# Start of a decoder layer reordered: query scale moved, bulk loads on another queue, angles first, matmuls on zeros

**Profiler page.** The page is one execution under the profiler, slowest core; times in us unless marked ns, Lnnn a source line. Parts: engine busy times, 40 slices in busy tenths (PEclk is TensorE's granted clock), DMA queues, the critical chain, the costliest instruction groups (busy, mean ns, idle before and its releaser), DMA issues.

```text
span 172.5 us, 3572 instructions; the slowest of 8 cores (165.6 to 172.5 us)
## 1 busy us (share of the span) xinstructions
PE 114.6 (66%) x1188; PEld 97.4 (56%) x1188; DVE 94.4 (55%) x191; ACT 55.1 (32%) x90; POOL 51.0 (30%) x61
## 2 busy tenths in 40 slices
PE   0099918017957698505335049779899999999960
PEld 0088905004634566504334037669689999999950
DVE  0007897257563597976399155625245763456453
ACT  0415230015222734531454071332461333032400
POOL 5602520087300254761207900001010435216202
PEclk9999995555696869985855555975999999999995
DMA  5683465784119774002301300000000000001001
GB/s 119 186 263 113 150 135 156 186 220 116 57 26 309 284 214 156 0 2 61 91 0 56 103 0 4 0 4 4 4 2 6 0 0 0 4 0 34 30 0 63
DMA packets 8834, 13.61 MB, mean 79 GB/s; under 512 B 1300, under 2 KB 7060, under 8 KB 8804
## 3 DMA queue, kind: packets, MB, share of 16 engines
q1 hardware_dynamic: 8592, 12.82, 25.9%
q0 software_dynamic: 224, 0.56, 1.3%
HBM read 10.67 MB, written 2.65 MB: 77 GB/s over the span
## 4 chain that ended last, share of the span: by engine, by line
PE 45%; DMA 23%; DVE 12%; issue 10%; ACT 4%; SPq 3%; DVEq 1%; POOL 1%; POOLq 0%; ACTq 0%
PE pv L1146 7%; DMA x_split_parts<-q 4%; DMA q_rows<-x_split_parts 4%; DMA q_rows<-s_split_parts 4%; PE chain L1031 4%; PE scores L1128 3%; DMA s_split_parts<-k 3%; DVE q L769 3%; PE max_scores L1100 3%; PE chain L1033 3%; DMA s_split_parts<-q 3%; PE chain L1032 3%; DMA probs<-in_s_wq 3%; PE max_scores L1031 3%; PE max_scores L1033 2%
## 5 line engine op out<-in xcount | busy, mean ns | idle before, releaser
L490 POOL TENSOR_TENSOR rstd<-rstd,minus_half 128x1 f32<-128x1 f32 x12 | 6.7, 557 | 64.2 <-DVE rstd L832 61.2
L602 ACT ACTIVATE probs<-scores 128x512 f32<-128x512 f32 x24 | 14.2, 597 | 22.3 <-PE scores L1128 22.0
L1146 PE MATMUL pv<-values,probs 128*64 128x64 f32 x384 | 18.7, 251 | 1.0 <-ACT probs L602 1.0
L1146 PEld LDWEIGHTS pv<-values,probs 128*64 128x64 f32 x384 | 16.6, 162 | 3.1 <-issue 2.5
L777 DVE TENSOR_REDUCE maxima<-max_scores 128x8 f32<-128x512 f32 x18 | 11.9, 687 | 6.9 <-PE max_scores L1100 6.8
L496 POOL TENSOR_TENSOR self_w_then_hidden<-s_k,self_w_then_hidden 128x512 fp32r<-128x512 f32 x7 | 9.0, 1290 | 13.1 <-ACT self_w_then_hidden L641 13.1
L769 DVE TENSOR_SCALAR q<-q_rows,small_inputs 96x2048 f16<-96x2048 f16 x10 | 8.4, 890 | 6.1 <-DMA q_rows<-x_split_parts 4.7
L473 POOL TENSOR_TENSOR rot<-rot,cos_sin 128x512 f32<-128x512 f32 x4 | 5.6, 1394 | 20.7 <-DMA cos_sin<-cos_sin_table 12.7
L1039 PE MATMUL chain<-q,probs 128*128 128x256 f32 x16 | 5.5, 507 | 8.5 <-ACT probs L645 8.5
L1128 PE MATMUL scores<-q,x_k 97*64 97x256 f16 x64 | 8.0, 342 | 4.6 <-DMA q<-maxima_t 4.6
L1123 PE MATMUL scores<-mask_k,ident_bf 128*128 128x512 bf16 x8 | 4.7, 588 | 9.1 <-DMA q<-maxima_t 9.1
(11 more groups left out here) (168 smaller groups left out, 354.7 us busy)
## 6 DMA issues: line engine op xcount, KB each, us to landing
probs<-in_late_w SPq DMA_DIRECT2D x2, 512.0 KB, 9.0
q<-in_f_wg SPq DMA_DIRECT2D x1, 1024.0 KB, 6.3
q<-in_f_wu SPq DMA_DIRECT2D x1, 1024.0 KB, 8.8
probs<-in_f_wd SPq DMA_DIRECT2D x2, 512.0 KB, 4.5
q<-in_x_T SPq DMA_DIRECT2D x2, 256.0 KB, 6.2
s_split_parts<-q SPq DMA_DIRECT2D x4, 128.0 KB
s_split_parts<-k SPq DMA_DIRECT2D x4, 128.0 KB
q_rows<-s_split_parts SPq DMA_DIRECT2D x2, 256.0 KB, 4.0
```

The lines of the kernel that those rows point to most:

```text
L602: nc.scalar.activation(PT[pr][:, bass.ts(x, 512)], psX[k % 2][:], ACT.Exp).then_inc(L.exp, 1)
L1146: last = nc.tensor.matmul(psO[pr][(h % 2) * SEQ:(h % 2 + 1) * SEQ, col:col + VW], PT[pr][:, bass.ts(h, SEQ)], vb(L, t)[:, pr, h * L.VS:h * ...
```

**Old kernel.**

- median of 3 runs: 173.02 us (172.21 to 173.71)
- the profiled execution's own time: 174.12 us
- its span, slowest core (core 3): 172.5 us (other cores 165.6 to 169.7)
- busy: TensorE matmul, VectorE, ScalarE, GpSimd: 66%, 55%, 32%, 30%
- chain that ended last: TensorE, DMA, VectorE, issue: 45%, 23%, 12%, 10%
- query weights land, table load, scaling: 6.25 us, 1.28 us, 0.63 us
- first and second group of 8 projection matmuls: 3.62 us, 1.89 us
- spread of the second half's queries (starts at 37.01 us): 2.87 us
- first exponential: starts at 42.57 us

**Computes.**

```python
def self_attn(x):
    q, k, v = proj(Wq, bq), proj(Wk, bk), proj(Wv, bv)      # 16 heads of 16
    scores = q @ k.T / math.sqrt(D)
    scores = where(causal, -inf, scores) + alibi
    return (softmax(scores) @ v) @ Wo.T + bo
def cross_attn(x, ctx, pos, ctx_pos):
    q, (k, v) = x @ Wq, split(ctx @ Wkv)                    # 32 heads of 8
    q, k = rope(q, pos), rope(k, ctx_pos)                   # cos and sin of pos * freqs
    return (softmax(q @ k.T * scale) @ v) @ Wout + bout
x = layernorm(x + self_attn(x))
x = layernorm(x + cross_attn(x, ctx_1024, fside, fside))
x = layernorm(x + (silu(x @ Wg.T) * (x @ Wu.T)) @ Wd.T)
```

**Patch.** The self-attention scale of 1/4 leaves the query weights and the query bias and goes into the columns that `spread_q` multiplies by. The first half of the late weights, the context, the biases and the tokens are issued by GpSimd instead of SyncE, or later there; the tokens once the first half's keys have been loaded. The positions get a small transfer of their own on ScalarE's queue, and the angles are made first. On SyncE the angles are stored before the first parts, and loaded behind the first shift row. TensorE runs 14 matmuls on zeros before its first projection.

```diff
+ROPE = {"rope_cols": 2, "pos": ANGLES}
+NWARM = 14
...
     @block.sync
-        load_late(0)
-        sp.dma_start(K3[C][:, :, 0:TOK], a["ctx_T"]...).then_inc(s_ctx, 16)
+        store_angles()
         move_rows(S, 0, 0)
         move_rows(S, 0, 1)
         load_rows(S, 0, 0)
         load_rows(S, 0, 1)
-        store_angles()
         move_rows(S, 1, 0)
         move_rows(S, 1, 1)
-        load_angles()
         load_rows(S, 1, 0)
         load_rows(S, 1, 1)
         shift_row(S, 0)
-        sp.dma_start(stream[:]..., a["x_tok"]...).then_inc(s_tok, 16)
+        load_angles()
         load_late(1)
...
     @block.gpsimd
-        pool.dma_start(biases[:], a["biases"]).then_inc(s_const, 16)
         nc.gpsimd.memset(minus_half[:], -0.5).then_inc(s_set, 1)
         pool.wait_ge(s_set, 1)
-        for t in range(NT):
-            zero_values(S, t)
         pool.dma_start(K3[S]..., a["s_k_rows"]...).then_inc(S.const_rows, 16)
         pool.dma_start(q3(S, 0)[S.SPLIT:S.ROWS_M], a["q_rows"]).then_inc(S.const_rows, 16)
-        pool.wait_ge(s_pack, 16)
-        nc.gpsimd.tensor_scalar(bqk[:, 0], bqk[:, 0], S.d ** -0.5, None, ALU.mult).then_inc(s_bq, 1)
+        for t in range(NT):
+            zero_values(S, t)
+        pool.wait_ge(s_x[1], 16)
+        waits_alone(pool)
+        pool.dma_start(late[0], a["late_w"][0]).then_inc(s_late[0], 16)
+        pool.dma_start(K3[C][:, :, 0:TOK], a["ctx_T"]...).then_inc(s_ctx, 16)
+        pool.dma_start(biases[:], a["biases"]).then_inc(s_const, 16)
         for t in range(NT):
             ctx_input(t)
         cw.split_low(pool, nc.gpsimd, "wk")
+        pool.wait_ge(S.kr[0], 32)
+        waits_alone(pool)
+        pool.dma_start(stream[:]..., a["x_tok"]...).then_inc(s_tok, 16)
         pool.wait_ge(S.vproj, NT)
         waits_alone(pool)
         pool.dma_start(q3(S, 1)[S.SPLIT:S.ROWS_M], a["q_rows"]).then_inc(S.const_rows, 16)
...
     @block.scalar
-        act.wait_ge(s_w["wq"], 16)
-        nc.scalar.activation(s_raw["wq"], s_raw["wq"], ACT.Copy, scale=S.d ** -0.5).then_inc(s_wq_scaled, 1)
-        act.wait_ge(s_bq, 1)
-        high(0, 0)
-        high(0, 1)
-        cw.split_high(act, "wk")
-        high(1, 0)
-        high(1, 1)
+        act.dma_start(rope_pack[:], a["rope_small"]).then_inc(s_rope, 16)
+        act.wait_ge(s_set, 1)
+        nc.scalar.activation(sin_of_half[:], minus_half[:], ACT.Sin).then_inc(s_first_sin, 1)
         act.wait_ge(s_angle, 9)
         nc.scalar.activation(angle[:, 3], angle[:, 0], ACT.Sin, scale=rope_cols[:, 1:2]).then_inc(s_sines, 1)
         nc.scalar.activation(angle[:, 2], angle[:, 2], ACT.Sin).then_inc(s_sines, 1)
+        act.wait_ge(s_pack, 16)
+        high(0, 0)
+        high(0, 1)
+        high(1, 0)
+        high(1, 1)
+        cw.split_high(act, "wk")
...
     @block.vector
-        dve.wait_ge(s_bq, 1)
+        nc.vector.memset(zeros[:], 0.0).then_inc(s_zeros, 1)
+        angles()
+        dve.wait_ge(s_pack, 16)
         low(0, 0)
         low(0, 1)
-        dve.wait_ge(s_pack, 16)
...
-        angles()
         low(1, 0)
+        low(1, 1)
         dve.wait_ge(s_const, 16)
         place_v(0)
         spread_q(S, 0)
-        low(1, 1)
         place_v(1)
...
     @block.tensor
-        pe.wait_ge(s_wq_scaled, 1)
+        pe.wait_ge(s_zeros, 1)
+        for _ in range(NWARM):
+            nc.tensor.matmul(psO[0][:], zeros[:, 0:P], zeros[:], start=True, stop=True)
         pe.wait_ge(s_x[0], 16)
+        pe.wait_ge(s_w["wq"], 16)
         project_raw(0, 0)
...
-        "s_heads": head_rows(16), "x_heads": head_rows(8),
+        "s_heads": head_rows(16) * np.float32(16 ** -0.5), "x_heads": head_rows(8),
```

More of the change, by code:

```diff
@@ L44 @@
 ANGLES = NT * TOK * 8 // P
-PACK = {"bqk": 2 * EC, "rope_cols": 2, "s_heads": 2, "x_heads": 4, "pos": ANGLES, "mask_q": SEQ, "mask_k": SEQ,
-        "ident": P}
+PACK = {"bqk": 2 * EC, "s_heads": 2, "x_heads": 4, "mask_q": SEQ, "mask_k": SEQ, "ident": P}
+ROPE = {"rope_cols": 2, "pos": ANGLES}
+NWARM = 14
 def waits_alone(eng):
@@ L213, in build @@
     pack = sb("small_inputs", [P, sum(PACK.values())], F32)
[L214 to L217, removed]
+    rope_pack = sb("rope_inputs", [P, sum(ROPE.values())], F32)
+    part = {}
+    for buf, widths in ((pack, PACK), (rope_pack, ROPE)):
+        at = 0
+        for n, width in widths.items():
+            part[n] = buf[:, at:at + width]
+            at += width
+    zeros = sb("zeros", [P, 512], BF16)
+    sin_of_half = sb("sin_of_half", [P, 1], F32)
     bqk = part["bqk"].rearrange("p (o c) -> p o c", o=2)
@@ L264, in build @@
     s_vset = sem("value_buffers_set")
-    s_bq = sem("bq_scaled")
+    s_rope = sem("rope_inputs_loaded")
+    s_zeros = sem("zeros_set")
+    s_first_sin = sem("first_sin")
     s_mask = sem("masks_cast")
-    s_wq_scaled = sem("s_wq_scaled")
     s_chi, s_clo = sem("ctx_high"), sem("ctx_low")
@@ L413, in _ @@
         sp.dma_start(s_raw["wv"], chunks(a["s_wv"])).then_inc(s_w["wv"], 16)
-        load_late(0)
-        sp.dma_start(K3[C][:, :, 0:TOK], a["ctx_T"].rearrange("p (t n) -> p t n", t=NT)).then_inc(s_ctx, 16)
+        store_angles()
         move_rows(S, 0, 0)
@@ L426, in _ @@
         shift_row(S, 0)
-        sp.dma_start(stream[:].rearrange("p t r e -> p (t r) e"), a["x_tok"].rearrange("(n p) e -> p n e", p=P))\
-            .then_inc(s_tok, 16)
+        load_angles()
         load_late(1)
@@ L506, in _ @@
         pool.dma_start(q3(S, 0)[S.SPLIT:S.ROWS_M], a["q_rows"]).then_inc(S.const_rows, 16)
-        pool.wait_ge(s_pack, 16)
-        nc.gpsimd.tensor_scalar(bqk[:, 0], bqk[:, 0], S.d ** -0.5, None, ALU.mult).then_inc(s_bq, 1)
+        for t in range(NT):
[3 more added lines that the diff above has]
+        pool.dma_start(late[0], a["late_w"][0]).then_inc(s_late[0], 16)
+        pool.dma_start(K3[C][:, :, 0:TOK], a["ctx_T"].rearrange("p (t n) -> p t n", t=NT)).then_inc(s_ctx, 16)
+        pool.dma_start(biases[:], a["biases"]).then_inc(s_const, 16)
         for t in range(NT):
@@ L511, in _ @@
         cw.split_low(pool, nc.gpsimd, "wk")
+        pool.wait_ge(S.kr[0], 32)
+        waits_alone(pool)
+        pool.dma_start(stream[:].rearrange("p t r e -> p (t r) e"), a["x_tok"].rearrange("(n p) e -> p n e", p=P))\
+            .then_inc(s_tok, 16)
         pool.wait_ge(S.vproj, NT)
@@ L877, in angles @@
             at, turns, cos, step = angle[:, 0], angle[:, 1], angle[:, 2], s_angle
-            dve.wait_ge(s_pack, 16)
+            dve.wait_ge(s_rope, 16)
             nc.vector.tensor_scalar(at, pos, rope_cols[:, 0:1], None, ALU.mult).then_inc(step, 1)
@@ L1378, in layout @@
     a["small"] = copy(np.concatenate([small[n] for n in PACK], 1))
+    a["rope_small"] = copy(np.concatenate([small[n] for n in ROPE], 1))
     start = 2.0 ** -0.5
```

**Predicted.** Up to 43 us no engine bounds, but a chain of transfers, hand-overs and waits: keys 2.7 us earlier, maxima 2.4 later, exponentials 3.8 later (46.4 instead of 42.57), the rest moving along; 176.8 us, range 173.2 to 180.5.

**Effect.** The edit cost 6.0% of the run time.

The changed kernel takes 183.71 us (median; the runs beside the kernel before have 172.84 us): the ratio is 1.060, with a 95% interval of 1.051 to 1.069. Some executions run a few per cent longer with a lower clock on one die (here one of four, 190.87 us); the ratios, and the times from here on, leave these out, so that the changed kernel stands at 183.1 us (182.5 to 184.3). The profiled execution took 183.1 us. Its slowest core spans 181.6 us, and the median core 180.0 us where it had 167.75 us before.

The account below looks back on a forecast made before the run.

Parts of the forecast that it names:

- The early gain: First projection: waits for its data alone, zeros warm the clock, group about 1.9 us instead of 3.62; key parts 2.7 us earlier.
- The keys: Loaded keys of the first self-attention half, which released the first maxima at 26.10 us: 2.7 us earlier, at 23.4 us.
- The rows: Last constant rows, on GpSimd behind keys and tokens: 5 us for the pair from 23.5; maxima at 28.5 us, 2.4 later.
- The cosine load: Behind the shift row, issued at 35.2 us: 8.4 us shrinks to about 5, landing at 40.2; product started at 35.16 before.
- The way from the product to the exponential: VectorE's product 0.7 us, spread 2.87, rotation and rounding 0.7 and 0.6, exponentials' table 1.3; exponentials start near 46.4 us.
- the rest moves along: After the first exponential, 3.8 us later than before: what follows moves along, bound as before.

**Why the prediction was right in its direction and too small.**

The main cause of the measured outcome is one small transfer that was put behind a wait. The first row maxima need the loaded keys and all three transfers of constant rows; the change lets GpSimd issue the last of those, 48 KB, only once the keys have landed, and behind the tokens. With this transfer alone put back ahead of the wait, the changed kernel takes 177.7 us instead of 183.1, 1.037 times the kernel of before instead of 1.060; put alone into the kernel of before, the late transfer makes it 177.9 us, 1.037 times its time. In the trace of the changed kernel the keys land at 27.1 us, the rows at 36.2, and the maxima begin at 36.3 instead of 26.1. That is about half of the loss; most of the rest goes with the cosine load, put behind the shift row, and some with the bulk loads.

Point by point:

- **The early gain** was forecast as 2.7 us, from the scaling that falls away, so that the first projection waits for its data alone, and from a warm first group. The size came out: the key parts' last store was on its way at 13.31 us instead of 15.88, 2.6 earlier, and the group took 1.89 us instead of 3.62. The ground held only in part, and the agreement is partly luck. The query weights, issued at 1.56 us, had landed 3.9 us later, but the 14 matmuls on zeros kept TensorE until 7.67 us, only 0.8 us ahead of the old start. An estimate from these rows: a cold group of 3.62 us from 5.5 us on would have ended near 9.1; the warm one ended at 9.56. So the zeros gave nothing here that the trace shows; no run leaves them out.
- **The keys** were to land at 23.4 us, which leaves the stores as long as before and gives no reason. This step failed. The store of the key parts took 10.02 us, not 5.60, and the keys landed at 27.1 us, later than before, when they had released the maxima at 26.1. The late weights, the context and the biases, which the change had put beside it on GpSimd's queue, account for about half of that: in the three kernels that have them there it took 9.5 to 10.0 us, in the three with them put back 7.3 to 8.2 (each on its slowest core). The rest isn't settled. The Trainium skill ("DMA: Bandwidth & Descriptors", section "Issuing engines are not separate DMA queues") says that transfers from all issuing engines run on the same 16 DMA engines and interleave; the traces agree: loads on GpSimd's queue made stores on SyncE's some 2 us longer.
- **The rows** were named as the added cost, and rightly. Their size failed: 5 us were put down for tokens and rows together behind the keys, and it was 9.2 (27.17 to 36.34 us), of which the rows' own transfer was 7.75. The ground given, that they queue behind the tokens, was the smaller part. Issued ahead of the tokens but still behind the keys they took 6.75 us and the kernel 181.2 us; issued at 21 to 22 us, ahead of the keys' landing, they took 3.7 us before the change and 4.5 in the changed kernel, which then took 177.7.
- **The cosine load** behind the shift row was forecast to take 5 us; it took 6.07. As forecast, VectorE had to have it before it could spread the second queries. What the forecast left out is what the shift row itself stands behind on SyncE, the second half's stores and loads: with the rows put back early the shift was ready at 32.7 us and its issue came at 37.8, and the cosine load behind it. So part of the loss was there whatever the rows did. With rows and bulk loads both put back, the kernel still took 1.029 times as long as before; with the cosine load ahead again as well, 173.1 us against 176.6, about 1.01 times.
- **The way from the product to the exponential** was put at 6.2 us and took 6.24, and **that the rest moves along** was right: 12.8 us later at the exponential, 12.2 us in the span, by the median core.

So the chain was named rightly, but for SyncE's order, and two terms of the sum were too small, the keys by 3.7 us and the rows behind them by 4.1; with a net 0.6 from the maxima to the cosine product this is the gap between a first exponential at 46.4 us, as forecast, and at 54.9. Both were durations read from a quiet stretch or from before, for transfers that the change puts into a crowd.

Why 48 KB takes 7 us there is shown only in part. The trace's records of single packets have the rows as six packets of 8 KB (the figures are those of each kernel's slowest core). Before the change these start 1.9 to 2.1 us after the issue. In the changed kernel they start 3.7 to 6.5 us after it, in among the tokens' 128 packets of 4 KB on the same queue; with the tokens issued half a microsecond behind them instead of ahead, 2.9 to 5.0 us after it, again among those. The DMA engines were busy for 0.68 of the time from 27.2 to 36.3 us in the changed kernel, as a mean of all 16; which of them carried the rows the records don't tell. No run issues the rows behind the keys without the tokens near them, so how much is due to the tokens and how much to the second half's stores stays open.

**What to carry to other kernels.**

When an issue is moved behind a wait, look for everything that stands after it on that queue, and ask which of it somebody waits for: here the tokens could wait, and 48 KB of constants behind them could not. A semaphore that several transfers count up is released by the last of them, so a constant that used to be early for certain becomes the bound without any change where it is used. The landing time of a small transfer is to be read where it will run, beside the traffic that will run with it, and not from the row where it runs today. And where matmuls on zeros are put in for the clock, look where they end: here they ran 2.2 us past the landing of the data.

**What was not expected of the hardware.**

- The same 48 KB of rows took 3.1 to 9.3 us to land on the slowest cores of the kernels of this study, with the same size and shape: 3.1 when issued at 20 us and 9.3 when issued at 26.7 behind the tokens and beside the cosine load.
- A cosine load of 512 KB took 4.3 to 6.4 us behind the shift row on those cores, 8.4 before the change, 11.7 when the tokens' 512 KB were issued 1.0 us ahead of it, and 12.5 when they were issued within 0.2 us of it; those then took 12.2.
- On the core shown, the 14 matmuls on zeros started 0.43 us apart (5.96 us by 14) to the end: 512 columns at the lower level of 1.2 GHz, the pace that matmuls of 512 columns have in the first maxima too, where the clock reads 0.50. The projection group right behind them took 1.89 us, as a second group did before. The granted clock of the profile reads 1.00 in both stretches, 1.90 to 7.60 us and 7.70 to 11.30 us. The trace's first record of the clock begins at 7.53 us (5.2 to 7.2 on the other cores), at the full level, and the column counts what lies ahead of it as full; there the durations have to be read:

```profile
1.90:7.60 5.70, 5.70 (x14) 2.06 (x15) 1.79 (x9) 1.59 (x4) 4.19 (x8) 1.00 0.74 179
7.70:11.30 3.60, 3.60 (x18) 3.19 (x17) 0.69 (x2) 0.84 (x2) 0.69 (x2) 1.00 0.57 159
...
27.20:36.30 9.10, 0.00 (x0) 0.00 (x0) 0.62 (x1) 0.00 (x0) 1.79 (x3) 0.50 0.68 170
```

These are stretches of the changed kernel, with the busy time of TensorE (matmuls, weight loads), VectorE, ScalarE and GpSimd, the granted clock, the DMA share and GB/s. In the third, TensorE waits for the rows, and the clock is at its lower level; the maxima that follow run at 0.50 too, as they did before the change.
